# Recurrent chunk kernel with a feed-forward gate: loads and stores of the chunk loops placed by level, turned loads in eighths, weight casts in units of 128 rows

## The diff under test

Three things change in the two chunk loops.

- Turned loads: a window is loaded by eight transposing DMAs. Before, all eight were issued together at chunks 0 and 8. Now one is issued in each of eight chunks, in row 0 behind level 0 of the chunk, in row 1 behind level 3 (`behind` is a wait of SyncE for the level's last product).
- Row 1: the store of y goes behind level 0, the load of s behind level 1, the load of g behind level 2 and the load of x behind level 4. Before, all went as soon as their own waits allowed, x first.
- Weight casts: 42 pieces of 256 to 1024 rows, one or two behind the attention of a chunk, become 98 units of 128 rows of 4 KB, three or four in a chunk: one ahead of the scaling of k, one between k and v, one ahead of the scaling of the attention, the rest behind it. The bytes of the 28 chunks are the same in sum.

```diff
+        def load_window_part(e, r, w, kt):
+            if kt == 0:
+                for j in range(4 * w, 4 * w + 4):
+                    e.wait_ge(*of("xnb stored", r, j))
+                if w >= 3:
+                    e.wait_ge(*of("vproj mm", r, WIN * (w - 2) - 1))
+            sig.up(f"w{w}", e.dma_start(out=xnT[w % 3][:, kt, :], in_=xnb_dram[r, cols(w), rows(kt)],
+                                        transpose=True), 16)
+            if kt == 7:
+                sig.mark(("xnT", r, w), f"w{w}")
+
+        def behind(e, r, n, li):
+            e.wait_ge(*of("U mm", r, n, li))
 # load_last becomes load_last_s, load_last_g and load_last_x, each with the wait for y (i - 4)
 # SyncE, row 0
             for n in range(NCH):
-                if n % WIN == 0 and n // WIN + 2 < NCH // WIN:
-                    load_window(e, 0, n // WIN + 2)
                 if n >= 4 and n % 2 == 0:
                     store_s(e, 0, (n - 4) // 2)
+                if n // WIN + 2 < NCH // WIN:
+                    behind(e, 0, n, 0)
+                    load_window_part(e, 0, n // WIN + 2, n % WIN)
 # SyncE, row 1
             for n in range(NCH):
-                if n % WIN == 0 and n // WIN + 2 < NCH // WIN:
-                    load_window(e, 1, n // WIN + 2)
                 if n >= 4 and n % 2 == 0:
                     store_s(e, 1, (n - 4) // 2)
+                if n + 1 < NCH:
+                    behind(e, 1, n, 0)
                 for i in range(len(last_tiles)):
-                    if load_at[i] == n:
-                        load_last(e, i)
                     if last_at[i] == n - 1:
                         store_y(e, i)
+                if n + 1 < NCH:
+                    behind(e, 1, n, 1)
+                loads = [i for i in range(2 * NT - 2) if load_at[i] == n]
+                for i in loads:
+                    load_last_s(e, i)
+                if n + 1 < NCH:
+                    behind(e, 1, n, 2)
+                for i in loads:
+                    load_last_g(e, i)
+                if n // WIN + 2 < NCH // WIN:
+                    behind(e, 1, n, 3)
+                    load_window_part(e, 1, n // WIN + 2, n % WIN)
+                if n + 1 < NCH:
+                    behind(e, 1, n, 4)
+                for i in loads:
+                    load_last_x(e, i)
 # GpSimd, casts
-        def cast_weights(e, piece):
-            if piece < 8:
-                out, in_ = [w[rows(piece), :].rearrange("p (a o) -> a p o", a=3) for w in (wqkvb_dram, wqkvT_d)]
-            elif piece == 8:
-                out, in_ = [w.rearrange("(a p) o -> p a o", a=8) for w in (woutb_dram, woutT_d)]
-            elif piece < 9 + KFF:
-                out, in_ = [w[piece - 9].rearrange("p (a k) c -> a p (k c)", a=2) for w in (w12b_dram, w12_d)]
+        def cast_weights(e, unit):
+            if unit < 24:
+                out, in_ = [w[rows(unit // 3), cols2(unit % 3)] for w in (wqkvb_dram, wqkvT_d)]
+            elif unit < 32:
+                out, in_ = [w[rows(unit - 24), :] for w in (woutb_dram, woutT_d)]
+            elif unit < 32 + 2 * KFF:
+                o, a = (unit - 32) // 2, unit % 2
+                out, in_ = [w[o].rearrange("p (a k) c -> a p (k c)", a=2)[a] for w in (w12b_dram, w12_d)]
             else:
-                part = slice(256 * (piece - 9 - KFF), 256 * (piece - 8 - KFF))
-                out, in_ = [w[part, :].rearrange("(a p) o -> p a o", a=2) for w in (w3b_dram, w3T_d)]
+                out, in_ = [w[rows(unit - 32 - 2 * KFF), :] for w in (w3b_dram, w3T_d)]
             sig.up("pc", e.dma_start(out=out, in_=in_), 16)
 # GpSimd, row 0
-            pieces = 9 + KFF + DFFP // 256
+            units = 24 + 8 + 2 * KFF + KFF
             for n in range(NCH):
+                casts = range(min(units, units * n // 28), min(units, units * (n + 1) // 28))
+                for unit in casts[0:1]:
+                    cast_weights(e, unit)
                 if n + 2 < NCH:
-                    scale_kv(e, 0, n + 1)
+                    scale_k(e, 0, n + 1)
+                for unit in casts[1:2]:
+                    cast_weights(e, unit)
+                if n + 2 < NCH:
+                    scale_v(e, 0, n + 1)
+                for unit in casts[2:3]:
+                    cast_weights(e, unit)
                 scale_attn(e, 0, n)
-                for piece in range(min(pieces, pieces * n // 28), min(pieces, pieces * (n + 1) // 28)):
-                    cast_weights(e, piece)
+                for unit in casts[3:]:
+                    cast_weights(e, unit)
```

More of the change, by code:

```diff
@@ L303, in cols, with cols2 @@
             return slice(t * 512, (t + 1) * 512)
+        def cols2(a):
+            return slice(a * D, a * D + D)
         def half(i):
@@ L385, in load_index, with load_last_s @@
             sig.mark(("idx", r), f"ix{r}")
-        def load_last(e, i):
+        def load_last_s(e, i):
             r, m = last_tiles[i]
@@ L391, in load_last, with load_last_g, load_last_x @@
             e.wait_ge(*of("s stored", r, m))
+            load(e, f"es{i % 4}", se_t[i % 4][:], s_dram[r, rows(m), :], "es", i)
+        def load_last_g(e, i):
+            r, m = last_tiles[i]
+            if i >= 4:
+                e.wait_ge(*of("y", i - 4))
+            load(e, f"eg{i % 4}", g_t[i % 4][:], g_dram[r, rows(m), :], "eg", i)
+        def load_last_x(e, i):
+            r, m = last_tiles[i]
+            if i >= 4:
+                e.wait_ge(*of("y", i - 4))
             load(e, f"ex{i % 4}", xe_t[i % 4][:], x_in[r, rows(m), :], "ex", i)
-            load(e, f"es{i % 4}", se_t[i % 4][:], s_dram[r, rows(m), :], "es", i)
-            load(e, f"eg{i % 4}", g_t[i % 4][:], g_dram[r, rows(m), :], "eg", i)
         def store_y(e, i):
@@ L519, in sync_program @@
             for n in range(NCH):
-                if n % WIN == 0 and n // WIN + 2 < NCH // WIN:
-                    load_window(e, 1, n // WIN + 2)
                 if n >= 4 and n % 2 == 0:
                     store_s(e, 1, (n - 4) // 2)
+                if n + 1 < NCH:
+                    behind(e, 1, n, 0)
                 for i in range(len(last_tiles)):
-                    if load_at[i] == n:
-                        load_last(e, i)
                     if last_at[i] == n - 1:
                         store_y(e, i)
+                if n + 1 < NCH:
[14 more added lines that the diff above has]
+                    load_last_x(e, i)
             for m in (NT - 2, NT - 1):
                 store_s(e, 1, m)
-                load_last(e, 2 * NT - 2 + (m + 2 - NT))
+                load_last_s(e, 2 * NT - 2 + (m + 2 - NT))
+                load_last_g(e, 2 * NT - 2 + (m + 2 - NT))
+                load_last_x(e, 2 * NT - 2 + (m + 2 - NT))
             for i in range(2 * NT - 3, 2 * NT):
@@ L541, in scale_kv, with scale_k @@
         def scale_kv(e, r, n):
+            scale_k(e, r, n)
+            scale_v(e, r, n)
+        def scale_k(e, r, n):
             e.wait_ge(*of("kn", r, n))
@@ L545, in scale_kv, with scale_v @@
             po_done(e.tensor_tensor(ka_sb[n % 2][:], kn_sb[n % 2][:], over(na_sb[:]), ALU.mult), "ka", r, n)
+        def scale_v(e, r, n):
             e.wait_ge(*of("v", r, n))
```

## What the kernel has to compute

```python
def recurrent(x, Wq, Wk, Wv, Wo, alpha, beta):      # 16 heads of 64, chunks of 64 tokens
    q, k, v = x @ Wq.T, normalized(x @ Wk.T), x @ Wv.T
    for each chunk of 64 tokens:
        out = softmax(causal(q k^T / 8)) v + 0.1 * q M
        for each token t of the chunk:
            M = M - alpha * (M k_t) k_t^T + beta * v_t k_t^T
    return out @ Wo.T
def ffn(x, ...):                                    # on the top 512 of 2048 tokens of each row
    idx = top_k(x @ w_router, 512)
    xs = x[idx];  h = rmsnorm(xs, g1)
    xa = attention(h @ W_qkv.T) @ W_out.T           # 16 heads, causal, over 512 tokens
    h2 = rmsnorm(xs + xa, g2)
    return x with rows idx set to xs + xa + (silu(h2 @ W1.T) * (h2 @ W2.T)) @ W3.T
xn = layernorm(x)
y = x + recurrent(xn, ...) * silu(ffn(xn, ...))
```

## Baseline

| | |
|---|---|
| time, median of 3 runs | 2089.66 us (2079.43 to 2106.73) |
| profiled execution | 2082.22 us |
| span of its slowest core (core 5) | 2080.7 us; all cores 2051.1 to 2080.7 us |
| granted TensorE clock, mean of a core | 0.898 to 0.908 |
| TensorE busy | 1564.0 us, 75% |
| VectorE, ScalarE, GpSimd busy | 50%, 44%, 20% |
| DMA, mean over the span | 119 GB/s |
| DMA queue of SyncE and of GpSimd | 166.68 MB and 76.26 MB |

### One profiled run, no edit

The page is one execution under the profiler, slowest core; times in us unless marked ns, Lnnn a source line. Parts: engine busy times, 40 slices in busy tenths (PEclk is TensorE's granted clock), DMA queues, the critical chain, the costliest instruction groups (busy, mean ns, idle before and its releaser), DMA issues.

```text
span 2080.7 us, 67128 instructions; the slowest of 8 cores (2051.1 to 2080.7 us)
## 1 busy us (share of the span) xinstructions
PE 1564.0 (75%) x26720; PEld 895.3 (43%) x26720; DVE 1048.8 (50%) x1877; ACT 920.2 (44%) x1893; POOL 408.8 (20%) x414
## 2 busy tenths in 40 slices
PE   1287867678897784776886777886888888989883
PEld 1144534445555452333433333332455555555551
DVE  4666746466676654333111333211566666667652
ACT  3345545456555551333321343322355555555551
POOL 0022212422222421232011232011111111111110
PEclk9999989899999997867998877998999999999996
DMA  9644594344334343601876401877334322333223
GB/s 209 174 93 77 103 85 92 78 107 84 45 64 89 69 124 124 220 2 41 257 216 218 175 15 41 262 218 191 99 109 132 119 96 99 119 114 119 89 84 102
DMA packets 189391, 247.23 MB, mean 119 GB/s; under 512 B 97440, under 2 KB 121504, under 8 KB 188960
## 3 DMA queue, kind: packets, MB, share of 16 engines
q1 hardware_dynamic: 106432, 166.68, 26.8%
q0 software_dynamic: 82656, 76.26, 18.4%
HBM read 207.55 MB, written 86.52 MB: 141 GB/s over the span
## 4 chain that ended last, share of the span: by engine, by line
PE 56%; issue 15%; DMA 13%; ACT 7%; DVE 6%; POOL 1%; another core or an unknown queue 0%; DVEq 0%; SPq 0%; ACTq 0%; POOLq 0%
PE pbW L1226 17%; PE pbW L1243 12%; DMA g_dram<-AR 6%; PE pbW L1274 5%; PE pbW L1354 5%; PE pbW L1464 4%; ACT AR L678 4%; DMA AR<-x 4%; PE pbW L1234 3%; PE pbW L1550 2%; PE pbW L1555 1%; DVE AR L1159 1%; PE pbW L1503 1%; DVE AR L1023 1%; PE pbW L1321 1%
## 5 line engine op out<-in xcount | busy, mean ns | idle before, releaser
L678 ACT ACTIVATE AR<-pbW 128x512 bf16<-128x512 f32 (+1 forms) x1097 | 603.7, 608 | 614.4 <-PE pbW L1234 268.0
L1226 PE MATMUL pbW<-AR 64*64 64x64 bf16 (+1 forms) x17888 | 476.4, 204 | 162.9 <-issue 97.0
L1226 PEld LDWEIGHTS pbW<-AR 64*64 64x64 bf16 x17888 | 397.5, 112 | 337.4 <-issue 335.2
L1023 DVE TENSOR_TENSOR AR<-pbW,AR 128x512 bf16<-128x512 f32 x372 | 256.6, 690 | 362.2 <-ACT AR L678 226.7
L1243 PE MATMUL pbW<-AR 128*64 128x512 bf16 x2048 | 298.4, 414 | 23.2 <-issue 21.0
L545 POOL TENSOR_TENSOR AR<-AR,na_sb 128x512 bf16<-128x512 bf16 x62 | 64.4, 1039 | 820.6 <-DVE AR L1003 560.3
L1243 PEld LDWEIGHTS pbW<-AR 128*64 128x64 bf16 x2048 | 104.3, 115 | 102.2 <-issue 44.4
L1274 PE MATMUL pbW<-AR 128*128 128x512 bf16 x512 | 125.9, 395 | 24.5 <-DVE AR L1003 22.8
L1354 PE MATMUL pbW<-AR 128*128 128x512 bf16 x512 | 127.6, 394 | 7.2 <-ACT AR L678 3.3
L560 POOL TENSOR_TENSOR AR<-AR,frec_sb 128x256 bf16<-128x256 bf16 (+1 forms) x64 | 80.2, 1252 | 226.1 <-DVE frec_sb L1152 226.1
L1234 PE MATMUL pbW<-id_bf,AR 64*64 64x64 bf16 x3040 | 87.3, 198 | 44.7 <-POOL AR L555 26.3
(11 more groups left out here) (116 smaller groups left out, 1735.0 us busy)
## 6 DMA issues: line engine op xcount, KB each, us to landing
AR<-x SPq DMA_DIRECT2D x64, 512.0 KB, 5.0
AR<-w12b_dram SPq DMA_DIRECT2D x44, 512.0 KB, 6.4
AR<-x POOLq DMA_DIRECT2D x32, 512.0 KB, 5.4
g_dram<-AR POOLq DMA_DIRECT2D x32, 512.0 KB, 6.0
AR<-g_dram SPq DMA_DIRECT2D x32, 512.0 KB, 5.9
y<-AR SPq DMA_DIRECT2D x32, 512.0 KB, 3.2
AR<-wqkvb_dram SPq DMA_DIRECT2D x12, 1024.0 KB, 10.4
w12b_dram<-w POOLq DMA_DIRECT2D x22, 512.0 KB
```

The lines of the kernel that those rows point to most:

```text
L678: ac_done(e.activation(out, in_, AF.Copy), *label)
L1023: dv_done(e.tensor_tensor(after, NU_B[:, :, 1, :], before, ALU.add), "U", r, n, li)
L1226: inst = e.matmul(out[half(i), hp], lhsT[half(i), hp, :], rhs[half(i), hp], start=first and hp in starts, stop=True, skip_group_check=True ...
```

## A guess before measuring

It took both loops as bound by the chain through a chunk's levels (TensorE, ScalarE, VectorE), not bytes. Gains of 13 + 3 + 8 + 5 + 2 - 2, about 29 us of 2089.66, gave 2061 us, range 2032 to 2092 us.

## Timing with the edit

Change in run time: -3.2%.

| | before | after |
|---|---|---|
| time, median | 2086.76 us (2079.43 to 2106.73, 4 runs) | 2019.64 us (2009.22 to 2072.84, 4 runs) |
| ratio | | 0.9681, 95% interval 0.9626 to 0.9735 |
| span of the slowest core of the profiled execution | 2080.7 us (core 5) | 2007.7 us (core 2) |
| granted TensorE clock, by core | 0.898 to 0.908 | 0.907 to 0.921 |
| packets of GpSimd's DMA queue | 82,656 | 27,456 |

The kernel became 3.2% faster, 67 us by the medians. Some executions of any kernel here are a few per cent longer than the others; the ratios leave them out, and where too few undisturbed runs were left no ratio is given.

A forecast was written before the change was run, and what follows sets the result against it.

The forecast's parts named there:

- Row 1 gains little ... I take 0 to 5 us: Loop of row 1: turned loads matter little, and placed loads and stores don't reach the chain; 0 to 5 us.
- 13 + 3 us: Row 0, 254.63 to 285.99 us: turned loads in eighths return about 13 us, and some 3 us in the chunk behind.
- 11 us, net of the cost of issue: Row 0's casts: 8 us for GpSimd's stand, 5 us in the first chunks, less 2 us for more cast issues.
- The long stretch at chunk 7: Row 0, 254.63 to 285.99 us: a chunk takes 31.4 us beside eight turned loads; undisturbed an estimated 18 us.
- The stand of GpSimd: Row 0, 336.70 to 374.19 us: GpSimd stands 26.44 us ahead of one scatter; if a cast backlog, even units gain 8 us.
- The 5 us put on lighter casts in the first chunks: First chunks of row 0: their casts get lighter, which gives a few more microseconds, 5 us in the sum.
- The cost of more cast issues: GpSimd: 56 more cast issues of about 1 us, mostly in idle time; 0 to 5 us, 2 us in the sum.

## Looking back

### Why the prediction was wrong

The forecast was 2061 us (2032 to 2092), a gain of 29 us; the measured time was 2019.64 us, a gain of 67 us and under the range. The direction was right, the largest term was missing.

**The main cause of the gain is the loop of row 1, by 44 us: the store of y and the loads of s, g and x no longer leave as one burst.** (Kernels that kept the burst took 540 to 550 us for this loop and those without it 506 to 508, so 32 us is the least by these runs.) Before, 1.8 MB were issued within 2 to 5 us at the start of nearly every chunk. TensorE stopped, often in the middle of a product, 19 times for over 1.6 us, 44.9 us in sum. On the core that was looked at, 16 of 19 such stops came 5 to 9 us behind a burst, each of the 19 met a 16,384-byte packet of instructions, and in 18 TensorE went on 1.3 to 1.6 us after that packet's end. With the four transfers placed behind levels 0, 1, 2 and 4, and nothing else changed, the loop took 507 us in place of 550, and 2.9 such stops were left. With the whole change but those four in one go behind level 2, it took 535 us and there were 10 stops. That the burst is what costs is shown; that it costs by holding up the instruction packets is an inference from their times. 18 of those 19 packets took 0.9 to 1.2 us, no longer than others of the loop, so they must have come late. The Trainium skill, page Runtime: NRT & Kernel Launch, section Instruction fetch mechanics, says that an engine refills its instructions in blocks of 16 KiB by DMA ahead of need and that crossing a block is mostly hidden. The trace agrees on the size; it disagrees on the hiding, which beside a burst fails by 1.6 to 3.8 us. The Trainium skill, page DMA: Bandwidth & Descriptors, section Queues, rings and completion order, says that each DMA engine takes turns between its queues packet by packet; that would make a fetch wait for data in front of it, but no run here isolates the turns.

**The step that failed: "Row 1 gains little ... I take 0 to 5 us".** It put at next to nothing what measured 44 us. It rested on three things. Each transfer had a chunk or more until it was needed; that is true and beside the point, since the cost was not to who waits for the data. The eight turned loads of row 1 went by without harm in a stretch where TensorE was busy for 87.67 of 100 us; the turned loads indeed cost nothing there (508 us with the eight together, 506 in eighths, once the rest was placed), but they were not the burst that mattered. And TensorE's 87.67% was read as a loop bound by the chain through the levels, so that only what reaches the chain by a wait could cost; with the placed transfers TensorE's matmuls go 10% faster through the same stretch (2,330 in 100 us in place of 2,113). The evidence was in the trace before: in the loop of row 1 TensorE waited 30.0 us for "issue" at one line alone, 20 times, up to 3.7 us. A wait without a releaser that comes in a few long pieces should have been asked about.

**The clock adds to it.** At 11 of the 19 stops on that core the granted clock fell to 0.50 for 3.4 or 6.8 us. Over the loop it was 48 us at the half clock before and 13 us after. At most half of those 35 us, some 18 us, can be time won by it (an estimate); the 39 us less of stops are the larger part. Both together are more than 44 us; part of a stop may fall into waits that were there anyway, which wasn't measured.

**Row 0: the size was right by luck.** The forecast had 27 us there; 28 us were measured. It gave 13 + 3 us to the turned loads in eighths and 11 us, net of the cost of issue, to the casts; measured, the casts alone gave 24 us and the eighths none. Alone, the eighths made row 0 36 us slower (684 us in place of 648) and the kernel 1.3 to 3.4% slower; taken out of the full change they made no difference (620 us both). The long stretch at chunk 7 (28.8 us, mean of the cores) was due to the casts beside the eight loads: with the casts alone in units, and the eight turned loads still together, it took 23.0 us, and their issue 13.86 us in place of 39.88. The eighths do shorten it further, to 17.5 us in the full change, but the first five chunks, which then hold turned loads too, take 98.6 us with them and 93.2 without.

Most of the loss with the eighths alone is again TensorE standing for no releaser: 81 us of such stops in the loop of row 0 in place of 54 (each over 1.6 us), one of them 13.03 us long, while the slowest instruction packet took 12.9 to 15.3 us in place of 1.9 to 2.4. Why a turned load in each chunk does this beside the casts in pieces, and not beside the units, is open. Such stops are left in row 0 after the change too, 17 of them with 46 us in sum.

**The stand of GpSimd was the casts', and all of it went, not half.** The forecast took 8 of 16 us for it, half of what it estimated the chunk to lose, in case it was a backlog of casts; the chunk became 10 us shorter (34.5 to 24.7 us, means of the cores), so the size was near. The stand of 21 to 30 us came at the same instruction, the third scatter of chunk 9, on every core of every kernel with the casts in pieces, and in none with units, whether these were spread over the chunk or all issued behind the attention. The packets of GpSimd's queue fell from 82,656 to 27,456 for the same data: 30 pieces with a dimension ahead of the rows had 1,728 packets of 4 bytes each. But a unit is also a smaller DMA, and the bytes of a chunk became even, so the packets aren't shown to be the cause; that the stand is a full queue fits the fixed place, and isn't shown either. With the units behind the attention row 0 took 635 us, and 624 with the units at four points, a difference within the scatter of this loop (620 and 634 us in two kernels with the same row 0).

**The 5 us put on lighter casts in the first chunks** came with the casts alone (the first five chunks took 92.5 us in place of 98.9), but not in the full change (98.6), where the eighths took them back (93.2 without the eighths).

**The cost of more cast issues was over-estimated.** A unit takes 0.54 us of GpSimd, not the 1 us of a piece (98 units, 53 us, against 42 pieces, 42 us), and the one ahead of the attention did no harm that can be seen.

### What to carry to other kernels

A wait of TensorE for "issue" of more than about a microsecond, in the middle of a product, is a sign to look at what the DMA queues were given 5 to 9 us earlier, and at the instruction packets beside it. In a loop where such stops come behind bursts, data that nobody is in a hurry for is better issued one transfer at a time over the whole period: here 1.8 MB in one go cost 44 us over 32 chunks, and the same bytes at four points left about one such stop within the loop. And for casts that GpSimd issues from DRAM to DRAM, look at the count of packets and not only at the bytes: here units of 128 rows needed a third of the packets and took 24 us off the loop.

### What the runs showed of the hardware that was not expected

- A part of a change can cost time alone and be free beside another: the turned loads in eighths cost 36 us of row 0 with the casts in pieces, and nothing with the casts in units.
- Instruction packets of 16,384 bytes, which took 0.99 us in the median in the loop of row 1, took up to 15.3 us where single turned loads ran beside the casts in pieces, and TensorE stood for 13 us.
- A cast of 384 rows of 4 KB with an outer dimension of 3 ahead of the rows, and one of 256 rows with an outer dimension of 2, ran with 1,728 additional packets of 4 bytes on average (7 or 9 ns each mostly); as units of 128 rows they ran nearly without.
- A stop of TensorE of 3.7 us was followed by 5.2 us at the 1.2 GHz level although it was busy for 4.92 us of them, so that stop cost more than its length.
